# Cross-attention with the keys on the partitions instead of transposed probabilities

### What is the reference?

```python
def _L0_xattn_ref(Q, K, V, WQ, WK, WV, WO, bO):
    q = (Q @ WQ).reshape(N, ql, HEADS, DK)
    k = (K @ WK).reshape(N, kl, HEADS, DK)
    v = (V @ WV).reshape(N, kl, HEADS, DV)
    compat = jnp.einsum('nqhk,nlhk->nhql', q, k) / math.sqrt(DK)
    weights = jax.nn.softmax(compat, axis=3)
    attn = jnp.einsum('nhqk,nkhv->nqhv', weights, v).reshape(N, ql, HEADS * DV)
    return attn @ WO + bO
...
x = x + _L0_xattn_ref(_layernorm(x), ctx_1024, ctx_1024, WQ, WK, WV, WO, bO)
x = x + _L0_attn_ref(_layernorm(x), ...)
x = x + _L0_ffn_ref(_layernorm(x), ...)
```

### Which lines change?

A group is now four pairs of heads of a batch, 512 columns of head and query, and there are 16 groups. The scores are computed with a tile of 128 keys on the partitions and the 512 columns in the free direction (13 tiles, three ring banks), so the probabilities come out in the layout that the second product wants as its moving operand; the second product holds the context as its stationary operand and writes the output transposed. The probability transposes and the output transposes are gone.

The softmax now runs over partitions and tiles. ScalarE copies each tile of scores to SBUF, VectorE keeps a running maximum; at the end TensorE transposes it, VectorE reduces it, and TensorE transposes it back, broadcast over the partitions. VectorE subtracts it from the stored scores, ScalarE takes the exponential in place and writes the high part, and the low part is made by GpSimd for the first three chunks of a group and by VectorE for the other four. GpSimd adds the exponentials up over the tiles; four one-column products with `ones` sum over partitions late in the second product, and four more transposes broadcast the reciprocals.

On each engine the work of group g is ordered beside that of group g+1: the second product of g beside the maximum and the exponentials of g+1, and the scores of g+1 beside the first high and low parts of g. The query product with WK and the output product with WV are done in blocks of 64 output rows by 64 columns, the first with 64 rows of contraction as well. The context's own parts (`ctxs`) are single and split in four pieces for each batch, and the loads of the next phase's weights come later: those of the self-attention once the last scores are computed.

The core of the diff follows; of the functions that it replaces, the removed lines are left out, since the kernel above has them.

```diff
-    NC = 4
-    CW = (SL - 1) // NC
-    CL = (NC - 1) * CW
-    SLP = NC * CW + 2
+    CH = [(j, min(j + 2, NJ)) for j in range(0, NJ, 2)]
+    NCH = len(CH)
+    PHC = 3
+    EARLY = 5
+    SLP = SL + SL % 2
-    assert NC * CW + 1 == SL and CW % 2 == 0 and SQ == DH and 0 < JR < P and NT == 8
...
+    RING = 3
+    assert SQ == DH and 0 < JR < P and NT == 8 and RW == 512 and NCH == 7 and NB % 2 == 0
+    def rows_of(j):
+        return P if j < JF else JR
...
+    psum1 = sb("psum1", [P, RW])
+    s_at = place[0]
+    S = [sb("S0", [P, NJ, RW]), sb("S1", [P, NJ, RW])]
+    s1_at = s_at + 4 * NJ * RW
+    PL = [sb(f"PL{n}", [P, NJ, RW], F32R, at=s_at + 4 * n * NJ * RW) for n in range(2)]
+    ctxs = sb("ctxs", [P, 2, NJ, D], F32R)
+    PH = sb("PH", [P, 2 * PHC, RW], F32R)
+    runmax = sb("runmax", [P, RW])
...
+            def split(b, k):
+                j0, j1, rows = 4 * k, min(4 * k + 4, NJ), P if k < 3 else JR
+                if k == 0:
+                    pool.wait_ge(raw_loaded, 32 * b + 32)
+                if b > 0:
+                    pool.wait_ge(av_done, NCH * (2 * b - 1) + min(2 * k + 2, NCH))
+                pool.tensor_copy(ctxs[0:rows, 0, j0:j1, :], raw[0:rows, j0:j1, :]).then_inc(ctx_hi, 1)
+                pool.wait_ge(ctx_hi, 4 * b + k + 1)
+                pool.tensor_tensor(ctxs[0:rows, 1, j0:j1, :], raw[0:rows, j0:j1, :],
+                                   ctxs[0:rows, 0, j0:j1, :].bitcast(F32), ALU.subtract).then_inc(ctx_ready, 1)
+            def add_sum(g, c):
+                pool.wait_ge(exp_done, NCH * g + c + 1)
+                if c == 1:
+                    if g > 0:
+                        pool.wait_ge(sum_done, NCH * g)
+                    pool.tensor_tensor(psum2[:], s_chunk(g, 0), s_chunk(g, 1), ALU.add).then_inc(sum_done, 1)
                 else:
+                    pool.wait_ge(sum_done, NCH * g + c - 1)
+                    into = psum2[0:chunk_rows(c), 0:CH[c][1] - CH[c][0], :]
+                    pool.tensor_tensor(into, into, s_chunk(g, c), ALU.add).then_inc(sum_done, 1)
+            def fold_sums(g):
+                pool.wait_ge(sum_done, NCH * g + NCH - 1)
+                if g > 0:
+                    pool.wait_ge(sum_filled, g)
+                pool.tensor_tensor(psum1[:], psum2[:, 0, :], psum2[:, 1, :], ALU.add).then_inc(sum_done, 1)
+            def probs_lo(g, c):
+                pool.wait_ge(ph_done, NCH * g + c + 1)
+                pool.wait_ge(sum_done, NCH * g + max(c, 1))
+                pool.tensor_tensor(pl_chunk(g, c), s_chunk(g, c), ph_chunk(c).bitcast(F32), ALU.subtract
+                                   ).then_inc(lo_first, 1)
+            for k in range(4):
+                split(0, k)
+            pool.wait_ge(ctx_ready, 4)
+            for c in range(1, EARLY):
+                add_sum(0, c)
+            for g in range(NG):
+                probs_lo(g, 0)
+                add_sum(g, EARLY)
+                probs_lo(g, 1)
+                add_sum(g, EARLY + 1)
+                pool.wait_ge(sum_done, NCH * g + NCH - 1)
+                probs_lo(g, 2)
+                fold_sums(g)
+                if g < NG - 1:
+                    for c in range(1, EARLY):
+                        if g % 2:
+                            split((g + 1) // 2, c - 1)
+                            if c == EARLY - 1:
+                                pool.wait_ge(ctx_ready, 2 * (g + 1) + 4)
+                        add_sum(g + 1, c)
             pool.wait_ge(wo_loaded, 16)
...
+                src = ps[:, ring_bank(n), :].rearrange("p (k n) -> p k n", k=KD)[:, :, 0:w]
+                act.activation(ctxT[:, 0, :, j0 * P:j0 * P + w], src, ACT.Copy).then_inc(ring_act, 1)
+            def keep_scores(g, j):
+                n, r = s_fill(g, j), rows_of(j)
+                act.wait_ge(ring_filled, n + 1)
+                act.activation(S[g % 2][0:r, j, :], ps[0:r, ring_bank(n), :], ACT.Copy).then_inc(ring_act, 1)
+            def exps(g, c):
+                act.wait_ge(sub_done, NCH * g + c + 1)
+                act.activation(s_chunk(g, c), s_chunk(g, c), ACT.Exp, scale=SCALE).then_inc(exp_done, 1)
+            def probs_hi(g, c):
+                act.wait_ge(exp_done, NCH * g + c + 1)
+                if c == 0 and g > 0:
+                    act.wait_ge(av_done, NCH * g)
+                if c >= PHC:
+                    act.wait_ge(av_done, NCH * g + c - PHC + 1)
+                act.activation(ph_chunk(c), s_chunk(g, c), ACT.Copy).then_inc(ph_done, 1)
...
+            def sums_copy(g):
+                act.wait_ge(inv_filled, g + 1)
+                if g > 0:
+                    act.wait_ge(oT_ready, KD * g)
+                act.activation(rinv[:], ps[:, X, :], ACT.Copy).then_inc(rinv_ready, 1)
+            def group(g):
+                more, far, turn = g < NG - 1, g < NG - 2, g % 2 == 0 and g < NG - 2
+                for j in range(NJ):
+                    if more:
+                        keep_scores(g + 1, j)
+                    if j in (0, 2, 4):
+                        probs_hi(g, j // 2)
+                    if j in (1, 3):
+                        exps(g, EARLY + j // 2)
+                    if j == 4 and g > 0:
+                        heads_copy(g - 1)
+                for n in range(NCH):
+                    if more and n == 2:
+                        exps(g + 1, 0)
+                    if turn:
+                        ctx_split_hi(g // 2 + 1, n)
+                    if n < 4:
+                        probs_hi(g, 3 + n)
+                    if far and n == 2:
+                        for k in range(KD):
+                            qp_split_hi(g + 2, k)
+                    if more and 1 < n <= EARLY:
+                        exps(g + 1, n - 1)
+                    if n == (5 if more else 3):
+                        sums_copy(g)
+            for g in range(NG):
+                group(g)
...
+            def tile_max(g, j):
+                n, r = s_fill(g, j), rows_of(j)
+                dve.wait_ge(ring_act, n + 1)
+                if j == 0:
+                    if g > 0:
+                        dve.wait_ge(mt_filled, g)
+                    dve.tensor_copy(runmax[:], ps[:, ring_bank(n), :]).then_inc(ring_dve, 1)
+                else:
+                    dve.wait_ge(ring_dve, n)
+                    dve.tensor_tensor(runmax[0:r, :], ps[0:r, ring_bank(n), :], runmax[0:r, :], ALU.max
+                                      ).then_inc(ring_dve, 1)
+            def row_max(g):
+                dve.wait_ge(mt_filled, g + 1)
+                dve.tensor_reduce(mrow[:], ps[:, Y, :].rearrange("p (t n) -> p t n", n=P), AX.X, ALU.max
+                                  ).then_inc(m_ready, 1)
+            def shift(g, c):
+                if c == 0:
+                    dve.wait_ge(mb_filled, g + 1)
+                n, r = CH[c][1] - CH[c][0], chunk_rows(c)
+                dve.wait_ge(ring_act, s_fill(g, CH[c][1] - 1) + 1)
+                dve.tensor_tensor(s_chunk(g, c), s_chunk(g, c),
+                                  ps[0:r, MB, :].unsqueeze(1).broadcast_to([r, n, RW]), ALU.subtract
+                                  ).then_inc(sub_done, 1)
+            def probs_lo(g, c):
+                dve.wait_ge(ph_done, NCH * g + c + 1)
+                dve.wait_ge(sum_done, NCH * g + max(c, 1))
+                dve.tensor_tensor(pl_chunk(g, c), s_chunk(g, c), ph_chunk(c).bitcast(F32), ALU.subtract
+                                  ).then_inc(lo_rest, 1)
...
+            def invert_sums(g):
+                dve.wait_ge(sum_filled, g + 1)
+                dve.reciprocal(isum[:], ps[:, X, 0:TG]).then_inc(inv_ready, 1)
+            def normalize(g):
                 dve.wait_ge(rinv_ready, g + 1)
...
+            def group(g):
+                more, far, turn = g < NG - 1, g < NG - 2, g % 2 == 0 and g < NG - 2
+                if g > 0:
+                    normalize(g - 1)
+                for j in range(NJ):
                     if more:
+                        tile_max(g + 1, j)
+                    if j in (0, 2):
+                        shift(g, EARLY + j // 2)
+                for n in range(NCH):
+                    if 0 < n < 5:
+                        probs_lo(g, 2 + n)
+                    if turn:
+                        ctx_split_lo(g // 2 + 1, n)
+                    if more and n == 0:
+                        row_max(g + 1)
+                    if more and n == 1:
+                        shift(g + 1, 0)
+                    if far and n == 2:
+                        for k in range(KD):
+                            qp_split_lo(g + 2, k)
+                    if more and 0 < n < EARLY:
+                        shift(g + 1, n)
+                    if n == (5 if more else 3):
+                        invert_sums(g)
+            for g in range(NG):
+                group(g)
...
+            def ring_free(n):
+                if n < RING:
+                    pe.wait_ge(wkT_copied, n + 1)
+                else:
```

(255 more changed lines are left out.)

517 lines of the change are left out of this document (120 added, 397 removed).

### What does the profiler show before the change?

How to read it: one execution, slowest core, us unless ns; L and a number is a source line. 1 busy time by engine, 2 the same in 40 slices (tenths; PEclk the granted TensorE clock), 3 DMA queues, 4 the chain that set the end, 5 groups by cost and what they waited for, 6 DMA issues and landing times.

```text
span 901.7 us, 16430 instructions
## 1 busy us (share of the span) xinstructions
PE 882.9 (98%) x6234; PEld 826.8 (92%) x6234; DVE 509.1 (56%) x1028; ACT 433.6 (48%) x975; POOL 119.2 (13%) x49
## 2 busy tenths in 40 slices
PE   6999999999999999999999999999999999999988
PEld 5899999999999999999999999999999999889988
DVE  6645555445555655555555555555446554487785
ACT  5544544445444544454445444544445444455642
POOL 6600021001300040004000400021000000325000
PEclk9999999999999999999999999999999999999999
DMA  7200020002000100001000100020000301050000
GB/s 248 74 1 1 1 73 1 1 1 74 0 0 0 73 0 0 0 11 62 0 0 0 73 0 0 0 73 0 0 0 11 129 1 44 5 175 2 2 2 24
DMA packets 14194, 26.19 MB, mean 29 GB/s; under 512 B 2760, under 2 KB 12240, under 8 KB 13136
## 3 DMA queue, kind: packets, MB, share of 16 engines
q1 hardware_dynamic: 11504, 25.18, 8.1%
q10 hardware_dynamic: 2656, 0.53, 0.3%
HBM read 25.18 MB, written 0.52 MB: 29 GB/s over the span
## 4 chain that ended last, share of the span: by engine, by line
PE 95%; DVE 3%; ACT 1%; issue 1%; DMA 0%; DVEq 0%
PE ps L1024 31%; PE ps L1117 21%; PE ps L1119 11%; PE ps L1009 10%; PE ps L944 8%; PE ps L1015 3%; PE ps L1039 3%; PE ps L999 2%; PE ps L1032 2%; PE ps L1138 1%; PE ps L1315 1%; ACT wp L532 0%; DVE heads L866 0%; PE ps L952 0%; DVE xn L667 0%
## 5 line engine op out<-in xcount | busy, mean ns | idle before, releaser
L1024 PE MATMUL ps<-ctxT,qp 128*128 128x400 f32 (+1 forms) x1536 | 333.9, 358 | 0.2
L1117 PE MATMUL ps<-ctxs,probsT 128*128 (+2 forms) x832 | 309.5, 409 | 0.0
L1024 PEld LDWEIGHTS ps<-ctxT,qp 128*128 128x128 f32 x1536 | 264.1, 189 | 4.9 <-DVE ctxT L686 1.9
L1119 PE MATMUL ps<-ctxs,probsT 128*128 (+2 forms) x832 | 232.0, 279 | 0.0
L693 DVE TENSOR_TENSOR probsT<-ps,probsT 128x512 fp32r<-128x512 f32 (+1 forms) x256 | 150.2, 587 | 126.2 <-ACT probsT L447 125.0
L1117 PEld LDWEIGHTS ps<-ctxs,probsT 128*128 128x128 f32 (+1 forms) x832 | 156.6, 188 | 29.2
L447 ACT ACTIVATE probsT<-ps 128x512 fp32r<-128x512 f32 (+1 forms) x256 | 131.9, 516 | 86.5 <-PE ps L1009 85.7
L1119 PEld LDWEIGHTS ps<-ctxs,probsT 128*128 128x128 f32 (+1 forms) x832 | 157.4, 189 | 0.0
L1009 PE MATMUL ps<-ident,probs 128*128 128x128 f32 (+1 forms) x832 | 132.9, 273 | 1.8 <-DVE probsT L693 1.0
L1009 PEld LDWEIGHTS ps<-ident,probs 128*128 128x128 f32 (+1 forms) x832 | 102.1, 140 | 11.5 <-issue 1.4
L457 ACT ACTIVATE probs<-ps,negmax 128x1200 f32<-128x1200 f32 x64 | 80.8, 1262 | 61.2 <-DVE negmax L714 61.2
(11 more groups left out here) (99 smaller groups left out, 873.7 us busy)
## 6 DMA issues: line engine op xcount, KB each, us to landing
raw<-in_ctx_dram SPq DMA_DIRECT2D x8, 1536.0 KB
WKs<-in_L_xattn_WK_dram SPq DMA_DIRECT2D x4, 256.0 KB, 4.9
WQs<-in_L_xattn_WQ_dram SPq DMA_DIRECT2D x4, 256.0 KB, 6.2
WVs<-in_L_xattn_WV_dram SPq DMA_DIRECT2D x1, 1024.0 KB, 11.7
nat<-in_L_attn_q_w_dram SPq DMA_DIRECT2D x1, 1024.0 KB, 5.7
nat<-in_L_attn_k_w_dram SPq DMA_DIRECT2D x1, 1024.0 KB, 8.3
nat<-in_L_attn_v_w_dram SPq DMA_DIRECT2D x1, 1024.0 KB, 10.6
WOs<-in_L_xattn_WO_dram SPq DMA_DIRECT2D x1, 1024.0 KB, 5.3
```

What stands on the lines that cost most here:

```text
L1024: ins = pe.matmul(ps[:, SC + n, 0:w], qp[:, a, k, :], ctxT[:, c, k, n * CW:n * CW + w], start=(r == 0), stop=(r == len(order) - 1))
L1117: pe.matmul(ps[:, ACC, :], probsT[0:r, 0, j, :], ctxs[0:r, b % 2, j, :, :].rearrange("p a d -> p (a d)"), start=(j == 0), stop=False)
L1119: ins = pe.matmul(ps[:, ACC, 0:D], probsT[0:r, 1, j, :], ctxs[0:r, b % 2, j, 0, :], start=False, stop=(j == NJ - 1))
```

### How long did it take before?

| what | value |
|---|---|
| median of three runs | 903.16 us (902.67 to 903.26) |
| the profiled execution's own time | 903.82 us |
| its span | 901.7 us |
| TensorE (PE) busy | 882.9 us, 98% |
| VectorE (DVE) busy | 509.1 us, 56% |
| ScalarE (ACT) busy | 433.6 us, 48% |
| GpSimd (POOL) busy | 119.2 us, 13% |
| mean granted TensorE clock | 0.998 |
| share of the chain that ended last | PE 95%, DVE 3%, ACT 1%, issue 1% |

### What was predicted before the run?

TensorE was taken to bound the cross-attention: -106 us of transposes, +27 added, +3 large products, -12 query and value products, about -88 us, with 13 us given back, for 828 us, range 811 to 860 us.

### Faster or slower?

The edit saved 3.3% of the run time.

The changed kernel takes 873.57 us (median; 871.49 to 874.76) against 903.21 us before, a ratio of 0.9666 (0.9654 to 0.9679): 3.3% faster. The forecast was 828 us with 811 to 860 us as its range, so the way was right and the size was not: 30 us were gained where 75 were forecast.

A forecast was written before the change was run, and what follows sets the result against it.

The forecast's parts named there:

- TensorE bounds the kernel, and transposes leave its path: Cross-attention: TensorE's work sets the time; 15 transposes a step removed, 1.65 us each step, 106 us in 64 steps.
- The sum of TensorE's work, -88 us: TensorE in the cross-attention: -106 + 27 + 3 - 12, about -88 us.
- The small products that sum over partitions: Added TensorE work in the groups: the small sum products, about 6 us.
- The two large products: Cross-attention on TensorE: 2,496 matmuls of 512 columns at 0.23 us, 574 us against 571 us before.
- the query and value products in blocks: TensorE: 19 us for query blocks, 15 to 28 us for value blocks, against about 56 us: 12 us less.
- the twelve small transposes of a group: Added TensorE work: 12 transposes for each of 16 groups, 21 us.
- The other engines stay below, so TensorE does not wait: In a group of 42 us: VectorE some 27, ScalarE 25, GpSimd about 27, near its limit only at batch turns.
- The way to end slower that I had named: Second product: serial shift, exponential, high and low parts lag, over 6 us a group, about 915 us; slower 0.04.
- Start and end, 13 us forecast: About 5 us lost at the start (maximum, then broadcast), 8 us at the end (last group awaits GpSimd's low parts).

### Why was the prediction right on the way and wrong on the size?

The forecast was 828 us (811 to 860) from a kernel at 903 us; the changed kernel took 873.6 us.

**TensorE bounds the kernel, and transposes leave its path: right, and shown.** The keys on the partitions make 13 transposes of probabilities and 2 of the output needless in each of 64 steps. With 832 transposes that nobody reads put back, as many as those of the probabilities, the changed kernel took 958 us (one run) instead of 874, and every group was longer by 0.108 us for each of its 52. This is the cause of the gain.

**The sum of TensorE's work, -88 us: nearly right, -81 us.** A batch took TensorE 94.75 us before; after, it takes 87.7 us, of which 3.0 are idle, so 84.6 us of work, 10.1 less, times eight. The terms miss in both directions. The small products that sum over partitions were forecast at 6 us and took 13 in 16 groups: four one-column float32 products show as eight records, and take 0.80 us, though they write one column each. The two large products, priced at 0.23 us a matmul, took 0.236 from start to start in the mean of one batch, 589 us instead of 574. Against that the query and value products in blocks took 35 us where 44 were allowed (1.09 and 1.08 us a group), and the twelve small transposes of a group 18 us where 21 were. Together these are some 10 us too many, and the kernel before was some 2 us dearer than its own terms as well.

**The other engines stay below, so TensorE does not wait: this is the step that failed.** I compared the busy time of each engine with the length of a group (27 of 42 us for VectorE) and saw room. The room is there (28 to 29 us in groups of 43 to 45), but it is not what counts: TensorE needs one small result, the reciprocals of the sums, at one place in its order, and it came 1.5 us late in each of fourteen groups, 21 us in all. Two causes happen to give the same 1.5 us. In even groups VectorE's order puts a context piece ahead of the reciprocal, and that piece hangs on transposes that TensorE has only just issued; with the reciprocal put ahead of it alone, seven of the fourteen waits went and the kernel took 862.3 us. In odd groups VectorE is late, since its subtraction with two SBUF inputs takes 2.0 to 2.9 us beside GpSimd instead of 1.22 alone; with nearly all of GpSimd's sums and context splits left out the other seven went, the even ones stayed, and the kernel took 852.8 us. I had priced that subtraction from one whose input came from PSUM. The way to end slower that I had named, softmax steps that don't keep up in the second product, was looked for in the right place but only as a loss of over 6 us a group (its 915 us are 5.4 us a group above 828); a loss of 1.5 us, from one small result, was not considered.

The Trainium skill states this on the page SBUF — State Buffer, section Who interferes with whom: "A DVE instruction with two SBUF inputs contends with a GpSimd instruction that reads SBUF". The same section calls the shared ports an exclusive lock and says that the order of issue decides which of the two blocks. The trace agrees: one that began at 405.44 us beside a GpSimd addition ending at 406.99 us ended at 408.07 us, 1.08 us later, about its own time alone (it was so, to 0.01 us, for all the full-size ones that began beside a GpSimd instruction), and the form with one input in PSUM kept its 1.21 us.

**The clock: not in the prediction.** The waits brought five stretches of 3.4 us with the granted clock at half (1.2 GHz) into the fourteen groups, 1.6 us each, 8 us in all. With the broadcast moved behind the last chunk of the second product both the waits and these five stretches were gone, and the kernel took 846.6 us: 27 us less for one number changed. In no kernel here did the clock fall in the middle without such a wait less than 4 us before. What decides after which of the waits it falls is open: it fell after four of the seven left with the reciprocal put ahead, after three of the seven left with GpSimd light, and with 832 transposes added it fell after none of the fourteen.

**Start and end, 13 us forecast: too little.** TensorE's idle gaps there add up to 18 us, 9.3 at the start (query parts, maximum, broadcast, query parts again, one behind the other) and 9.1 at the end (waiting for GpSimd's low parts, the last reciprocals and the last output); before there were some 2 to 4 us. With the half-clock stretches beside them they come to about 22 us.

The miss of 46 us is then 7 of work, 21 of waits, 8 of clock in the groups, and some 9 at start and end, the last being what remains of the sum.

The outcome in one sentence: taking the transposes off TensorE was worth 81 us, and 51 us of that were lost again, the larger part (29 us) to the reciprocals, one small result for which TensorE waited 1.5 us in fourteen groups, and to the clock that fell behind these waits.

### What carries over to other kernels?

When an engine at 98% gives up work, compare more than busy times: for each small result that it waits for, write down what stands ahead of the producer in its order, and whether one of those things hangs on what the waiting engine has just issued. Put such a wait behind the longest piece of work that doesn't need it; here that one place in the order was worth 27 us, nearly as much as the 30 us that the whole change had brought. And price an operation by one with its operands in the same memories: a subtraction of two SBUF tiles on VectorE is another instruction than one with a PSUM input as soon as GpSimd works beside it.

### What did the hardware show that was not expected?

- VectorE, 128x1024 float32 subtraction with two SBUF inputs: 1.22 us when GpSimd was idle at its start; begun beside a GpSimd instruction it ended 1.08 us after that one's end, in 24 of 24 cases (mostly 2.01 or 2.64 us in all, 5.54 us the longest); with one input in PSUM 1.21 us either way. It works in both directions: a GpSimd cast that takes 1.05 us took 2.04 us when such a subtraction was held ahead of it (406.93 us).
- Gaps of TensorE of 1.5 us, once in 43 to 45 us of dense work, were followed within 4 us by 3.4 us with the granted clock at half in five of fourteen cases, in none of fourteen with 5.6 us more of transposes in each group. With seven such gaps left, one in some 87 us, it was four of seven and three of seven.
- A float32 product with one output column takes 0.10 us a record, almost as long as a transpose of 128 columns (0.11 us).
